# Layer-1 cross-attention of a fused two-layer kernel: the order in which stacked queries, rows of maxima, masks and scaled values are made ready

## What was changed

The ones in KS, and both masks, are made by GpSimd: the masks are now filled in their final tiles, where VectorE had cast them from mask_f. In batch 0 the transfers of stacked queries go by groups of four heads. The first group goes ahead of the maxima, then the four transfers of maxima go, then the other three groups of queries. TensorE waits for each group of four heads by itself. The keys of batch 0 are stacked before the queries are stored. The scaling of the values into V1, which VectorE did between the tenth and the eleventh maximum, comes behind the last NM. Semaphores of three all-partition reductions are shared, which changes no order; those hunks are left out below.

```diff
--- before.py
+++ after.py
@@ -227,7 +227,6 @@
             return st2.enter_context(nc.sbuf_tensor(name, shape, dt))
 
 
-        mask_f = sb2("mask_f", [P, 2, P])
         mask = sb2("mask", [P, P], BF16)
         mask4 = sb2("mask4", [P, HC // 2, SP], BF16)
         hmask = sb2("hmask", [P, HC])
@@ -761,7 +757,7 @@
                     sp.dma_start(q1d[b, u, c], src.bitcast(F32)).then_inc(s_q1d[b][c], 16)
 
             def stack_queries1(b, c, i):
-                js = slice(0, HC) if b == 0 else slice(4 * i, 4 * i + 4)
+                js = slice(4 * i, 4 * i + 4)
                 slots = js if b == 0 else slice(HC, HC + 4) if i == 0 else slice(0, 4)
                 sp.wait_ge(s_q1d[b][c], 32)
                 for row, u in ((QH, 0), (QL, 1), (QH2, 0)):
@@ -778,16 +774,19 @@
             sp.wait_ge(s_a1e, K_DONE)
             for u, k in enumerate("hl"):
                 sp.dma_start(k1d[u], K1[k][:].bitcast(F32)).then_inc(s_k1d, 16)
+            stack_keys1(0)
             sp.wait_ge(s_a1e, Q_DONE[0] - 1)
             store_queries1(0, 0)
             sp.wait_ge(s_a1e, Q_DONE[0])
             store_queries1(0, 1)
-            stack_keys1(0)
-            for c in range(NC):
-                stack_queries1(0, c, 0)
+            stack_queries1(0, 0, 0)
             sp.wait_ge(s_a1e, NM_JOB[0] + 2)
             for c in range(NC):
-                stack_max1(0, c, 0)
+                for i in range(2):
+                    stack_max1(0, c, i)
+            stack_queries1(0, 0, 1)
+            for i in range(2):
+                stack_queries1(0, 1, i)
             stack_keys1(1)
             sp.wait_ge(s_comb, GR)
             sp.wait_ge(s_a1e, Q_DONE[1] - 1)
@@ -975,11 +974,12 @@
             pool.wait_ge(s_l1c, 2)
             nc.gpsimd.affine_select(out=hmask[:], in_=hmask[:], compare_op=ALU.is_ge, fill=0.0, base=D1 - 1,
                                     pattern=[[D1, HC]], channel_multiplier=-1).then_inc(s_l1c, 1)
-            nc.gpsimd.memset(mask_f[:], 0.0).then_inc(s_l1c, 1)
-            pool.wait_ge(s_l1c, 4)
-            nc.gpsimd.affine_select(out=mask_f[:, 0, :], in_=mask_f[:, 0, :], compare_op=ALU.is_ge, fill=-1e30, base=0,
-                                    pattern=[[-1, P]], channel_multiplier=1).then_inc(s_l1c, 1)
-            nc.gpsimd.affine_select(out=mask_f[:, 1, :], in_=mask_f[:, 1, :], compare_op=ALU.is_ge, fill=-1e30, base=0,
+            nc.gpsimd.memset(mask4[:], 0.0).then_inc(s_l1c, 1)
+            nc.gpsimd.memset(mask[:], 0.0).then_inc(s_l1c, 1)
+            pool.wait_ge(s_l1c, 5)
+            nc.gpsimd.affine_select(out=mask4[:], in_=mask4[:], compare_op=ALU.is_ge, fill=-1e30, base=0,
+                                    pattern=[[0, HC // 2], [-1, SP]], channel_multiplier=1).then_inc(s_l1c, 1)
+            nc.gpsimd.affine_select(out=mask[:], in_=mask[:], compare_op=ALU.is_ge, fill=-1e30, base=0,
                                     pattern=[[1, P]], channel_multiplier=-1).then_inc(s_l1c, 1)
             pool.wait_ge(s_bvo, 1)
             nc.gpsimd.tensor_tensor(bvo[:], bvo_raw[:], bvo_h[:].bitcast(F32), ALU.subtract).then_inc(s_bvo, 1)
@@ -990,6 +990,10 @@
             nc.gpsimd.memset(V1["h"][:, :, :, D1:D1 + 1], 1.0).then_inc(s_l1c, 1)
             nc.gpsimd.memset(V1["l"][:, :, :, D1:D1 + 1], 0.0).then_inc(s_l1c, 1)
             nc.gpsimd.memset(vb[:], 0.0).then_inc(s_l1c, 1)
+            for c in range(NC):
+                pool.wait_ge(s_l1c, 12 + c)
+                nc.gpsimd.memset(KS[HD * c + QM:HD * c + QM + 1].bitcast(F32), 1.0).then_inc(s_l1c, 1)
+            pool.wait_ge(s_l1c, 14)
 
             def scaled_means(n, g):
                 rstds(pool, 4 * g)
@@ -1004,8 +1008,8 @@
                 pool.wait_ge(s_gam, n + 1)
                 nc.gpsimd.tensor_tensor(xs, xs, ys, ALU.add).then_inc(s_res, 1)
 
-            pool.wait_ge(s_vb, 1)
-            nc.gpsimd.partition_all_reduce(vb[:, 1:2], vb[:, 0:1], P, RMAX).then_inc(s_vbr, 1)
+            pool.wait_ge(s_bounds, 3)
+            nc.gpsimd.partition_all_reduce(vb[:, 1:2], vb[:, 0:1], P, RMAX).then_inc(s_bound, 1)
             for k in range(K1S):
                 if k not in R1V:
                     pool.wait_ge(s_ex1, k + 1)
@@ -1716,8 +1720,6 @@
             tile_output(TILES - 1)
             nc.vector.memset(ones_rows[:].bitcast(F32), 1.0).then_inc(s_ones, 1)
             nc.vector.tensor_copy(ident_b[:], ident[:]).then_inc(s_ones, 1)
-            for c in range(NC):
-                nc.vector.memset(KS[HD * c + QM:HD * c + QM + 1].bitcast(F32), 1.0).then_inc(s_ones, 1)
             def max1(i):
                 b, t, c = i // (TB * NC), i // NC % TB, i % NC
                 dve.wait_ge(s_mx1, i + 1)
@@ -1729,7 +1731,8 @@
                 dve.wait_ge(s_a1, j + 1)
                 if b > 0:
                     for c in range(NC):
-                        dve.wait_ge(s_qs[0][c][0], 64)
+                        for i in range(2):
+                            dve.wait_ge(s_qs[0][c][i], 64)
                 nc.vector.tensor_scalar(NM[:, HALF * half:HALF * half + HALF], tbank[j % 2][0:H1], -1.0, None,
                                         ALU.mult).then_inc(s_a1e, 1)
 
@@ -1766,9 +1769,6 @@
                 rest_first(j)
             dve.wait_ge(s_l1c, 3)
             key_blocks(0)
-            dve.wait_ge(s_l1c, 6)
-            nc.vector.tensor_copy(mask[:], mask_f[:, 1]).then_inc(s_ones, 1)
-            nc.vector.tensor_copy(mask4[:], mask_f[:, 0:1, 0:SP].to_broadcast([P, HC // 2, SP])).then_inc(s_ones, 1)
             for j in range(5, 8):
                 rest_first(j)
             for i in range(TB * NC):
@@ -1778,26 +1778,25 @@
                     rest_first(9)
                 if i == VB_AFTER:
                     dve.wait_ge(s_a1e, 10)
-                    dve.wait_ge(s_l1c, 11)
+                    dve.wait_ge(s_l1c, 12)
                     nc.vector.tensor_reduce(vb[0:S, 0:1], V1f[0:S].rearrange("p b h d -> p (b h d)"), AX.X, ALU.max,
-                                            apply_absolute_value=True).then_inc(s_vb, 1)
-                if i == VS_AFTER:
-                    dve.wait_ge(s_vbr, 1)
-                    link(dve, nc.vector.tensor_scalar(vs1[:, 2:3], vb[:, 1:2], 1e-30, None, ALU.max))
-                    link(dve, nc.vector.tensor_scalar(vs1[:, 2:3].bitcast(U32), vs1[:, 2:3].bitcast(U32), 0x7F800000, None,
-                                                      ALU.bitwise_and))
-                    link(dve, nc.vector.reciprocal(vs1[:, 0:1], vs1[:, 2:3]))
-                    link(dve, nc.vector.tensor_scalar(vs1[:, 0:1], vs1[:, 0:1], 16384.0, None, ALU.mult))
-                    nc.vector.tensor_scalar(vs1[:, 1:2], vs1[:, 2:3], 1.0 / 16384.0, None, ALU.mult)
-                    for b in range(B):
-                        ins = nc.vector.tensor_scalar(V1["h"][0:S, b, :, 0:D1], V1f[0:S, b], vs1[0:S, 0:1], None, ALU.mult)
-                    link(dve, ins)
-                    for b in range(B):
-                        nc.vector.scalar_tensor_tensor(out=V1["l"][0:S, b, :, 0:D1], in0=V1f[0:S, b], scalar=vs1[0:S, 0:1],
-                                                       in1=V1["h"][0:S, b, :, 0:D1], op0=ALU.mult, op1=ALU.subtract) \
-                            .then_inc(s_v1, 1)
+                                            apply_absolute_value=True).then_inc(s_bounds, 1)
             for half in range(2):
                 max1_rows(0, half)
+            dve.wait_ge(s_bound, 3)
+            link(dve, nc.vector.tensor_scalar(vs1[:, 2:3], vb[:, 1:2], 1e-30, None, ALU.max))
+            link(dve, nc.vector.tensor_scalar(vs1[:, 2:3].bitcast(U32), vs1[:, 2:3].bitcast(U32), 0x7F800000, None,
+                                              ALU.bitwise_and))
+            link(dve, nc.vector.reciprocal(vs1[:, 0:1], vs1[:, 2:3]))
+            link(dve, nc.vector.tensor_scalar(vs1[:, 0:1], vs1[:, 0:1], 16384.0, None, ALU.mult))
+            nc.vector.tensor_scalar(vs1[:, 1:2], vs1[:, 2:3], 1.0 / 16384.0, None, ALU.mult)
+            for b in range(B):
+                ins = nc.vector.tensor_scalar(V1["h"][0:S, b, :, 0:D1], V1f[0:S, b], vs1[0:S, 0:1], None, ALU.mult)
+            link(dve, ins)
+            for b in range(B):
+                nc.vector.scalar_tensor_tensor(out=V1["l"][0:S, b, :, 0:D1], in0=V1f[0:S, b], scalar=vs1[0:S, 0:1],
+                                               in1=V1["h"][0:S, b, :, 0:D1], op0=ALU.mult, op1=ALU.subtract) \
+                    .then_inc(s_v1, 1)
             combine(2, og1[0])
 
             def group_sums(g, part):
@@ -2307,7 +2306,7 @@
                 o, j = score1[k % 2], h % HC
                 if a == 0 and h == 0:
                     pe.wait_ge(s_ks[b], 16 * 6)
-                if a == 0 and (h % HC == 0 or (b > 0 and h % HC == 4)):
+                if a == 0 and h % 4 == 0:
                     pe.wait_ge(s_qs[b][c][h % HC // 4], 64)
                 slot = j if b == 0 else (HC + j) % QSLOTS
                 r = slice(HD * c, HD * c + QROWS)
```

(19 more changed lines are left out.)

## The computation

```python
x = x + _L1_xattn_ref(_layernorm(x, axis=-1), ctx_1024, ctx_1024, ...)

def _L1_xattn_ref(queries, keys, values, Wq, bq, Wk, bk, Wv, bv, Wo, bo):
    q = (queries @ Wq.T + bq).reshape(N, L, H, -1)
    k = (keys @ Wk.T + bk).reshape(N, S, H, -1)
    v = (values @ Wv.T + bv).reshape(N, S, H, -1)
    D = k.shape[-1]
    sm = jnp.einsum('nlhd,nshd->nlhs', q, k) / math.sqrt(D)
    causal_mask = jnp.triu(jnp.ones((L, S), dtype=bool), k=1)
    sm = jnp.where(causal_mask[None, :, None, :], -jnp.inf, sm)
    sm = jax.nn.softmax(sm, axis=-1)
    attn = jnp.einsum('nlhs,nshd->nlhd', sm, v)
    new_values = attn.reshape(N, L, H * D)
    return new_values @ Wo.T + bo
```

## Where the time went without the edit

| what | value |
|---|---|
| median of 3 runs | 1792.37 us (1791.41 to 1794.11) |
| the profiled execution: time, span | 1794.92 us, 1793.2 us |
| busy share TensorE, VectorE, ScalarE, GpSimd | 86%, 69%, 39%, 50% |
| transfers QS<-NM, share of the chain that ended last | 1% |
| granted clock, slices 33 to 38 of 40 (1434 to 1703 us) | 0.6, 0.5, 0.6, 0.5, 0.5, 0.6 |
| score products (L2314), first and last start | 1485.0 us, 1636.4 us |

### Profiler output for the unedited kernel

One profiled execution on the slowest core, in us unless ns is written; L12 is line 12 of the kernel. 1 busy time (PEld: TensorE's weight loads), 2 busy tenths in 40 slices (PEclk: granted clock), 3 DMA queues, 4 the chain that ended last, 5 costly groups with the idle time before them and its releaser, 6 DMA issues.

```text
span 1793.2 us, 44866 instructions
## 1 busy us (share of the span) xinstructions
PE 1548.0 (86%) x18016; PEld 1271.2 (71%) x18016; DVE 1238.0 (69%) x2496; ACT 705.9 (39%) x1313; POOL 898.2 (50%) x861
## 2 busy tenths in 40 slices
PE   1889999999999999999999986299998855888798
PEld 0677787778777777777887764299987833565587
DVE  8758777777777577778777776244478676555775
ACT  1334444444444444444444442155544514232122
POOL 4246555655664255665566552477555616222322
PEclk9999999999999999999999997599999965655699
DMA  9125333533352224353335315577775481600101
GB/s 218 37 59 130 90 79 94 131 86 83 95 130 65 69 62 107 94 131 75 93 94 131 81 46 199 212 260 265 243 259 203 143 167 16 111 9 1 36 12 36
DMA packets 83378, 199.60 MB, mean 111 GB/s; under 512 B 17740, under 2 KB 40836, under 8 KB 82790
## 3 DMA queue, kind: packets, MB, share of 16 engines
q1 hardware_dynamic: 79430, 186.47, 39.0%
q0 software_dynamic: 3744, 10.26, 1.5%
HBM read 104.47 MB, written 39.72 MB: 80 GB/s over the span
## 4 chain that ended last, share of the span: by engine, by line
PE 50%; DVE 21%; POOL 7%; ACT 6%; DMA 6%; issue 5%; DVEq 1%; ACTq 0%; SPq 0%; POOLq 0%
PE ps L1937 20%; PE ps L2036 10%; PE ps L1970 5%; PE ps L2016 5%; PE ps L2017 5%; DMA latf<-wexp 4%; POOL PR L871 3%; DVE PR L1430 3%; ACT hf L1186 2%; POOL wst L883 2%; DVE hf L1622 2%; ACT hs_h L1188 2%; DVE mxs L1364 2%; PE ps L2314 1%; DMA QS<-NM 1%
## 5 line engine op out<-in xcount | busy, mean ns | idle before, releaser
L871 POOL TENSOR_TENSOR PR<-PT 128x512 f16<-128x512 f32 (+1 forms) x416 | 441.1, 1070 | 425.5 <-ACT PT L1094 424.6
L1094 ACT ACTIVATE PT<-ps 128x512 f32<-128x512 f32 (+1 forms) x576 | 323.9, 596 | 367.3 <-PE ps L2017 367.0
L2036 PE MATMUL ps<-V_h,PT 128*128 128x65 f16 (+1 forms) x2304 | 325.3, 197 | 27.6 <-DVE PR L1430 21.9
L2036 PE MATMUL ps<-V_l,PT 128*128 128x65 f16 (+1 forms) x2304 | 320.7, 195 | 0.0
L2036 PE MATMUL ps<-V_l,PR 128*128 128x65 f16 (+1 forms) x2304 | 319.1, 195 | 0.0
L2036 PE MATMUL ps<-V_h,PR 128*128 128x65 f16 (+1 forms) x2304 | 318.6, 195 | 0.0
L2036 PEld LDWEIGHTS ps<-V_h,PT 128*128 128x128 bf16 (+1 forms) x2304 | 227.0, 99 | 122.8 <-issue 48.0
L1364 DVE TENSOR_REDUCE mxs<-ps 128x1 f32<-128x736 f32 x256 | 235.0, 918 | 48.3 <-PE ps L1970 48.2
L2016 PE MATMUL ps<-QA,KA 128*128 128x512 f32 (+1 forms) x576 | 248.3, 431 | 5.5 <-DMA QB<-maxT 4.9
L2017 PE MATMUL ps<-QB,KB 65*128 65x512 f32 (+1 forms) x576 | 231.4, 402 | 0.0
L2036 PEld LDWEIGHTS ps<-V_l,PT 128*128 128x128 bf16 (+1 forms) x2304 | 229.1, 99 | 0.7
(11 more groups left out here) (352 smaller groups left out, 3620.0 us busy)
## 6 DMA issues: line engine op xcount, KB each, us to landing
wup<-wsplit SPq DMA_DIRECT2D x46, 1024.0 KB, 5.3
QA<-Q_h SPq DMA_DIRECT2D x64, 256.0 KB, 4.6
latf<-wexp SPq DMA_DIRECT2D x32, 512.0 KB, 4.4
wsplit<-wst SPq DMA_DIRECT2D x32, 512.0 KB, 2.9
KA<-K_h SPq DMA_DIRECT2D x32, 275.5 KB, 3.1
KA<-K_l SPq DMA_DIRECT2D x32, 275.5 KB, 4.0
KB<-K_h SPq DMA_DIRECT2D x32, 275.5 KB, 5.4
QB<-Q_l SPq DMA_DIRECT2D x32, 256.0 KB, 5.5
```

What stands on the lines that cost most here:

```text
L871: nc.gpsimd.tensor_tensor(PR[0:m, s % RING, :], PT[0:m, s % RING, :], upper(s)[0:m], ALU.subtract).then_inc(s_rem_pool, 1)
L1094: nc.scalar.activation(PT[0:m, s % RING, :], score_banks[s % 2][0:m], ACT.Exp, scale=HD ** -0.5).then_inc(s_exp, 1)
L2036: mm = nc.tensor.matmul(pv_bank[:, q, :], p, v, start=(kt == 0 and q == 0 and k == 0), stop=(kt == KT - 1 and k == 3), skip_group_check=True)
```

## Expected

A transfer was taken to bound the kernel: the last maxima queued behind 3 MB of queries. 13.7 + 5.2 us, less 1.5 and 0.5, gave 1792.4 - 16.9 = 1775.5 us, range 1769 to 1783 us.

## Timing with the edit

The edit saved 0.94% of the run time.

The changed kernel took 1779.99 us (median of 5 runs, 1774.55 to 1783.11) against 1794.11 us before on the same chip (5 runs, 1791.41 to 1799.1; the 1792.37 us above is the median of the first three of them). The medians are 14.1 us apart. The ratio taken over all the runs, and not over the two medians alone, is 0.9906, with a 95% interval of 0.9886 to 0.9925: of 1794.1 us that is 16.9 us (13.5 to 20.5). The profiled execution took 1779.99 us, with a span of 1778.2 us against 1793.2.

The account below looks back on a forecast made before the run.

Parts of the forecast that it names:

- The wait for the maxima shrinks from 16.18 us to about 2.5, 13.7 us off.: Transfer of the last maxima into QS: with 0.79 MB of queries ahead instead of 3 MB, 13.7 us come off.
- VectorE's shorter work brings NM, the negated maxima, 5.2 us earlier.: VectorE ahead of the maxima: ones 1.3 us, mask casts 1.8, TensorE's idling for the scaling 2.1; together 5.2 us.
- The scaling and the combining behind NM give 1.5 us back: VectorE behind NM: scaling delays combining (3.36 us) and sums formerly done in dead time; about 1.5 us given back.
- The other groups of queries cost 0.5 us.: Batch 0's other three query groups: land some 7 us apart, the first near the fifth head's need; 0.5 us allowed.
- GpSimd is idle when it gets its new work.: GpSimd, given the ones and masks: claimed to be idle at that time; no cost given.
- The gain reaches the end.: Later steps: they hang on this chain, not on absolute times, so the 16.9 us should reach the end.
- A slower kernel of 1800 us by a clock that falls further.: Two later slices: clock falls, each 45 us becomes 54, fifth head waits 7 us; about 1800 us; slower, chance 0.03.

## Looking back

### Why the prediction was right

The kernel got faster, as forecast, and 1779.99 us lies within 1769 to 1783 us, 4.5 us above the 1775.5 us named. The medians are 14.1 us apart, and the ratio over all runs gives 16.9 us; that 16.9 had been forecast to the digit is luck. The main cause of the measured outcome is the place of the rows of maxima in the transfer queue. With all stacked queries put ahead of them again, and all else as changed, their transfer stood 18.18 us in the chain that ended last and the kernel took 1793.54 us; with the transfers' new order and grouping as the only change to the kernel before (and the keys stacked earlier), it took 1780.3 us against 1794.9. The sum came out near the measurement partly because a gain and losses that were all put too small offset each other: at the first score product 20.5 us were gained, at the first normalisation 17.8, at the end of the profiled pair 15.0. Point by point, with times up to an event counted from the start of the last write of the layer-0 experts' output, which lies ahead of the change:

- *The wait for the maxima shrinks from 16.18 us to about 2.5, 13.7 us off.* Right. From the start of the last write of NM to the first score it was 17.0 us and is 3.1, 13.9 us less; from the end of that write it is 2.4. The Trainium skill (DMA: Bandwidth & Descriptors, Queues, rings and completion order) says that descriptors are consumed in ring order on each DMA engine. The traces agree with it as far as they go: a transfer of 16 KB issued behind 3 MB kept TensorE idle for 19.06 us, behind 0.79 MB that had landed for 3.13 us.
- *VectorE's shorter work brings NM, the negated maxima, 5.2 us earlier.* Mis-sized: it was 6.6 us. The writes of ones were put at 1.3 us and gave 3.6. The 1.3 us is what TensorE's transposes gained; the other 2.3 us came behind them, where TensorE, idle for 1.37 us in place of 2.69, was granted 1.00 of its clock in the 7 us that followed instead of 0.51. With the two writes alone put back on VectorE the 3.6 us and the clock were gone. The forecast had no clock in this term. The first maximum's product came 5.02 us behind the first write of its keys in place of 6.43, 1.4 us for the mask casts where 1.8 were forecast. The scaling taken from among the maxima brought NM 1.6 us forward in the pair and 1.9 when it was undone alone, where 2.1 were forecast. This term is shown up to the first normalisation only, where it leaves 4.6 us both with the old order of transfers and with the new one. In whole times it does not stand clear of the scatter: with all of the change but the order, the ratio to the kernel before was 0.9983 (0.9963 to 1.0004), and the transfers alone took 1780.3 us against 1779.99 for the whole change.
- *The scaling and the combining behind NM give 1.5 us back; the first normalisation comes 8.7 us after NM instead of 21.4.* Mis-sized: it came 10.3 us after the end of NM, and of the 20.5 us gained at the first score 2.8 were given back. (The two figures of the forecast do not agree either: 12.7 us less from NM on, beside 13.7 us off the wait, is 1.0 given back and not 1.5.) The forecast took the combining of the layer-0 experts at its 3.36 us of before, when GpSimd had nothing to do. Behind the scaling it overlaps GpSimd's rests and took 5.72 us. The Trainium skill (SBUF — State Buffer, Who interferes with whom) says that a VectorE instruction with two inputs in SBUF contends with a GpSimd instruction that reads SBUF. The trace agrees: both are of that kind, and with the scaling put back among the maxima the combining ended before GpSimd began and took 3.36 us. Leaving the scaling there does not save those 2.4 us: three small sums behind the combining then ran beside GpSimd, at 0.96 to 1.01 us in place of 0.16. The move of the scaling is therefore worth nothing up to the first normalisation: without it this came at 43.92 us, with it at 43.97.
- *The other groups of queries cost 0.5 us.* They cost nothing that the profile shows: among the score products TensorE waited for transfers twice, each time for maxima, 3.1 us in batch 0 and 4.6 us in batch 1 (5.1 before).
- *GpSimd is idle when it gets its new work.* Right as far as it matters: its masks were written by 1434.3 us, and the first product that reads one started at 1443.0; its ones were written by 1444.3, and the first score product, which needs them, started at 1464.3.
- *The gain reaches the end.* Not all of it: at the first normalisation it was 17.8 us, at the end of the profiled pair 15.0. What was lost lies in stretches where TensorE's clock stood lower. The same twelve products near the end show part of it. The chain before:

```profile
1700.72 3.03 PE ps L1937 x12
```

and after:

```profile
1684.18 4.46 PE ps L1936 x12
```

That is 1.4 us; another 1.6 us went earlier, most of it where 22 products took 3.30 us in place of 1.98. It is not shown to be an effect of the change: behind the first normalisation all six programs profiled here do the same, and the stretch took 303.0 to 306.5 us. In four of the six the twelve products took 4.45 to 4.62 us, in two 3.03 and 3.06. The profile of before happened to be among the short ones, that of after among the long ones. The forecast had no term for this.
- *A slower kernel of 1800 us by a clock that falls further.* It did not come about: the clock did fall some 7 us earlier than before (at about 1450 us against 1457) and came back earlier too (1518 against 1532), and the span's mean was 0.912 against 0.909.

### What to carry to other kernels

A small transfer that many wait for should be issued ahead of bulk transfers whose data is needed later; it is worth looking in the queue's timeline at what stands before it. When a dead time is removed, ask which work was hidden in it and which engine it then meets: here VectorE became the limit of the next 20 us, and work put behind the wait cost as much as it had saved ahead of it. And compare profiles from an event ahead of the change to an event behind it, since whole times here scatter by several us from run to run of one kernel (1774.55 to 1783.11 us for the changed one).

### What the runs showed of the hardware that was not expected

- A short pause had a price beyond its length. With the writes of ones on VectorE, TensorE idled 2.69 us ahead of its second transposes and ran the 7 us behind them at 0.51, in all three such kernels; with the writes on GpSimd it idled 1.37 us and ran them at 1.00, in all three of those. The Trainium skill (TensorE: Matmul & The Clock Gate, What's actually happening) says that a gate sets the clock by how busy TensorE has been recently, which agrees with this pair; the next point does not fit it if busy is read as the profile's busy time.
- TensorE can be busy for long, as the profile counts it, and still be at half its clock. In the changed kernel it was busy without a break from 1560 to 1610 us, at 0.50 all the while. By stretch, the same kernel from 1496 to 1516 us, with 18.16 of 20 us busy, columns as above (TensorE's busy time first, the granted clock third from the end):

```profile
1496.00:1516.00 20.00, 18.16 (x166) 12.63 (x167) 10.60 (x29) 11.10 (x22) 8.84 (x10) 0.50 0.00 1
```

- Beside GpSimd's rests, a small and a large VectorE instruction came to the same length: sums over 128x4 elements took 0.96 to 1.01 us in place of 0.16, combining instructions of 128x256 took 1.01 us each (4.03 us for four) in place of 0.42. One of the rests takes 1.01 us itself (4.04 us for four).
- The filling of QS, the stacked queries, is slow: 116 to 118 GB/s with the transfer engines full, where other stretches of these kernels reached over 300 GB/s. Each of its transfers of queries writes 16 rows. The Trainium skill (SBUF — State Buffer, Door 1: The DMA port swizzle) has 104 GB/s measured for 16 partitions, which reach 4 of 16 ports; the trace is near that figure, and no run here varied the number of rows.
